# Spreading the inverse softmax sums of a cross-attention over 128 partitions: through memory for all units but the last

### Which function is being tuned?

```python
x = x + self_attention(layernorm(x))            # LSTM, Gaussian windows
...
q = (Q @ WQ).reshape(N, ql, HEADS, DK)          # Q = layernorm(x)
k = (K @ WK).reshape(N, kl, HEADS, DK)          # K = V = context, kl = 1500
v = (V @ WV).reshape(N, kl, HEADS, DV)
compat = jnp.einsum('nqhk,nlhk->nhql', q, k) / math.sqrt(DK)
weights = jax.nn.softmax(compat, axis=3)
attn = jnp.einsum('nhqk,nkhv->nqhv', weights, v).reshape(N, ql, HEADS * DV)
x = x + attn @ WO + bO
...
x = x + expert_ffn(layernorm(x))                # 4 experts of width 512, routed by argmax
```

### What was edited?

The inverses of units 0 to 6 are stored from `recips` to a row in memory by the sync engine's queue, and read back from there into all 128 partitions of `sum_recip`. The row holds the four inverses of a partition side by side, so `take_u` reads them with a step of 4 elements. `take_u` comes 5 slots after the sums in place of 3, and the feed-forward part of the first half starts 2 slots later. Unit 7 keeps its way over TensorE and ScalarE.

```diff
+        recip_mem = nc.dram_tensor("recip_mem", (2, max(NQ)), F32).ap()
...
-        F = UNITS // 2 * CH + WEIGH_LAG + 4
+        F = UNITS // 2 * CH + WEIGH_LAG + 6
...
+            for n in range(UNITS - 1):
+                QB = NQ[unit(n)[0]] // 4
+                kept_row = recip_mem[n % 2:n % 2 + 1, 0:4 * QB]
+                sp.wait_ge(s["recip_done"], n + 1)
+                sp.dma_start(kept_row.rearrange("o (p i) -> (o p) i", i=4), recips[0:QB, n % 2, :]).then_inc(s["recip_out"], 16)
+                sp.wait_ge(s["recip_out"], 16 * (n + 1))
+                need(sp, "u_taken", n)
+                sp.dma_start(sum_recip[:, 0:4 * QB], kept_row.to_broadcast((D, 4 * QB))).then_inc(s["recip_home"], 16)
...
                 need(pe, "maxed", (CH - 1) * (n + 1))
-                need(pe, "recip_copied", n - 1)
+                need(pe, "recip_done", n - 1)
...
-                need(pe, "u_taken" if e % 2 else "recip_copied", UNITS - 1 + e // 2)
+                if e == 2:
+                    need(pe, "recip_copied", 1)
+                else:
+                    need(pe, "u_taken" if e % 2 else "recip_done", UNITS - 1 + e // 2)
...
-                if k - 1 in SUMS_AT:
-                    spread_recip(SUMS_AT[k - 1])
...
-            spread_recip(UNITS - 2)
             expert(0, 0)
             sums(UNITS - 1)
             expert(0, 1)
             spread_recip(UNITS - 1)
...
-                if k - 2 in SUMS_AT:
-                    copy_recip(SUMS_AT[k - 2])
                 beside(k, 2)
-            copy_recip(UNITS - 2)
             copy_recip(UNITS - 1)
...
-                need(dve, "recip_copied", n + 1)
+                if n < UNITS - 1:
+                    need(dve, "recip_home", 16 * (n + 1))
+                else:
+                    need(dve, "recip_copied", 1)
...
+                    inverses = sum_recip[:, 0:NQ[h]].rearrange("p (n t i) -> p i n t", i=4, t=T[h])
+                    m = v.tensor_tensor(u_sum[:, :, b * T[h]:(b + 1) * T[h]].rearrange("p (i n) t -> p i n t", i=4),
+                                        u_ps(n).rearrange("p (i n t) -> p i n t", i=4, t=T[h]), inverses, ALU.mult)
...
-                if k - 3 in SUMS_AT:
-                    take_u(SUMS_AT[k - 3])
+                if k - 5 in SUMS_AT:
+                    take_u(SUMS_AT[k - 5])
...
-            take_u(UNITS - 2)
             select(0, 0)
             invert_sums(UNITS - 1)
+            take_u(UNITS - 2)
             select(0, 1)
             take_u(UNITS - 1)
```

More of the change, by code:

```diff
@@ L169, in decoder_layer @@
             "bO_added q_ps q_hi_done q_lo_done "
-            "scored copied maxed turned max_found spread subbed prob_done prob_added weighted tail_added sums_ps recip_done recip_spread recip_copied u_taken projected x2_done "
+            "scored copied maxed turned max_found spread subbed prob_done prob_added weighted tail_added sums_ps recip_done recip_out recip_home recip_spread recip_copied u_taken projected x2_done "
             "bo_added beta_added logit_ps route_step b1_in b1_hi b1_lo routed chosen_ps chosen_done bias_ps bias_done expert_ps selected "
@@ L473, in query @@
                     need(pe, "q_lo_done", 4 + max(which - 1, 0))
-                    need(pe, "recip_copied", which % 2 * 2)
+                    need(pe, "recip_done", which % 2 * 2)
                 for n in range(4):
@@ L771, in copy_recip @@
             def copy_recip(n):
-                need(act, "recip_spread", n + 1)
+                need(act, "recip_spread", 1)
                 need(act, "u_taken", n)
@@ L1072, in take_u @@
                 h, b = unit(n)
-                need(dve, "recip_copied", n + 1)
+                if n < UNITS - 1:
+                    need(dve, "recip_home", 16 * (n + 1))
+                else:
+                    need(dve, "recip_copied", 1)
                 need(dve, "weighted", CH * (n + 1))
                 need(dve, "projected", h)
-                v.tensor_tensor(u_sum[:, :, b * T[h]:(b + 1) * T[h]], u_ps(n).rearrange("p (n t) -> p n t", n=H),
-                                sum_recip[:, 0:NQ[h]].rearrange("p (n t) -> p n t", n=H), ALU.mult).then_inc(s["u_taken"], 1)
+                if n < UNITS - 1:
+                    inverses = sum_recip[:, 0:NQ[h]].rearrange("p (n t i) -> p i n t", i=4, t=T[h])
+                    m = v.tensor_tensor(u_sum[:, :, b * T[h]:(b + 1) * T[h]].rearrange("p (i n) t -> p i n t", i=4),
+                                        u_ps(n).rearrange("p (i n t) -> p i n t", i=4, t=T[h]), inverses, ALU.mult)
+                else:
+                    m = v.tensor_tensor(u_sum[:, :, b * T[h]:(b + 1) * T[h]], u_ps(n).rearrange("p (n t) -> p n t", n=H),
+                                        sum_recip[:, 0:NQ[h]].rearrange("p (n t) -> p n t", n=H), ALU.mult)
+                m.then_inc(s["u_taken"], 1)
             def add_attention(h):
```

### What did one profiled run look like?

How to read it: one execution, slowest core, us unless ns; L and a number is a source line. 1 busy time by engine, 2 the same in 40 slices (tenths; PEclk the granted TensorE clock), 3 DMA queues, 4 the chain that set the end, 5 groups by cost and what they waited for, 6 DMA issues and landing times.

```text
span 281.4 us, 4767 instructions; the slowest of 8 cores (275.1 to 281.4 us)
## 1 busy us (share of the span) xinstructions
PE 258.5 (92%) x1489; PEld 185.4 (66%) x1489; DVE 193.1 (69%) x544; ACT 144.7 (51%) x366; POOL 106.7 (38%) x127
## 2 busy tenths in 40 slices
PE   2669999998899999988899899999999999999993
PEld 2357788887586565756678677777766666556642
DVE  2476655535957999798666777866679668894445
ACT  3334554224735656663546667765467657841032
POOL 6200000020003553454453747566467657870101
PEclk9999999999957999999689999999999999999978
DMA  4994337300000000000000000000000000000000
GB/s 118 276 318 137 108 111 215 102 8 1 2 0 0 3 2 0 2 1 2 0 0 0 3 1 0 0 2 0 0 2 2 0 1 2 0 0 0 2 1 16
DMA packets 12700, 10.15 MB, mean 36 GB/s; under 512 B 590, under 2 KB 11646, under 8 KB 12675
## 3 DMA queue, kind: packets, MB, share of 16 engines
q1 hardware_dynamic: 12675, 9.84, 12.0%
HBM read 9.73 MB, written 0.11 MB: 35 GB/s over the span
## 4 chain that ended last, share of the span: by engine, by line
PE 76%; DVE 13%; issue 5%; ACT 2%; DMA 1%; POOL 1%; SPq 0%; DVEq 0%; POOLq 0%
PE ps L537 23%; PE ps L502 20%; PE ps L426 5%; PE ps L436 3%; DVE cell_parts L939 3%; PE ps L588 3%; DVE ring L1052 3%; PE ps L567 3%; PE ps L559 3%; PE ps L442 2%; PE ps L476 2%; PE ps L550 2%; PE ps L451 2%; PE ps L437 2%; DVE run_max L1037 2%
## 5 line engine op out<-in xcount | busy, mean ns | idle before, releaser
L384 POOL TENSOR_TENSOR prob_sum<-prob_sum,ring 125x416 f32<-125x416 f32 (+1 forms) x74 | 84.8, 1146 | 58.5 <-ACT ring L769 55.5
L537 PE MATMUL ps<-ring,ctx_nat 125*128 125x416 f32 (+1 forms) x192 | 88.2, 553 | 0.0
L765 ACT ACTIVATE ring<-ps 125x416 f32<-125x416 f32 (+1 forms) x96 | 51.9, 540 | 34.4 <-PE ps L537 15.3
L1052 DVE TENSOR_TENSOR ring<-ring,ps 125x480 f32<-125x480 f32 (+2 forms) x117 | 61.1, 531 | 0.1
L769 ACT ACTIVATE ring<-ring 125x416 f32<-125x416 f32 (+1 forms) x96 | 54.2, 570 | 5.3 <-DVE ring L1052 5.3
L502 PE MATMUL ps<-q_hi,ctxT_hi 128*125 128x416 f32 (+1 forms) x96 | 54.8, 571 | 1.7 <-DVE q_lo L1014 1.7
L1037 DVE TENSOR_TENSOR run_max<-run_max,ps 125x480 f32<-125x480 f32 (+2 forms) x77 | 45.2, 587 | 8.8 <-PE ps L502 7.8
L537 PEld LDWEIGHTS ps<-ring,ctx_nat 125*128 125x128 f32 x192 | 36.5, 195 | 8.9 <-issue 4.5
L502 PE MATMUL ps<-q_lo,ctxT_hi 128*125 128x416 f32 (+1 forms) x96 | 36.6, 381 | 0.0
L502 PE MATMUL ps<-q_hi,ctxT_lo 128*125 128x416 f32 (+1 forms) x96 | 36.6, 381 | 0.0
L426 PEld LDWEIGHTS ps<-lstm_h,whh 22*20 22x20 f32 x448 | 17.0, 103 | 29.5 <-DVE lstm_h L946 26.2
(11 more groups left out here) (146 smaller groups left out, 316.9 us busy)
## 6 DMA issues: line engine op xcount, KB each, us to landing
ctx_nat<-ctx SPq DMA_DIRECT2D x4, 750.0 KB
ring<-ctxT SPq DMA_DIRECT2D x2, 750.0 KB, 9.4
w_sb<-w SPq DMA_DIRECT2D x1, 1024.0 KB, 12.7
ctx_nat<-ctxT SPq DMA_DIRECT2D x1, 750.0 KB, 11.2
u_sum<-ctxT SPq DMA_DIRECT2D x1, 750.0 KB, 12.9
ring<-wqT SPq DMA_DIRECT2D x1, 512.0 KB, 4.1
ring<-wkT SPq DMA_DIRECT2D x1, 512.0 KB, 5.8
ring<-wvT SPq DMA_DIRECT2D x1, 512.0 KB, 7.2
```

What stands on the lines that cost most here:

```text
L384: g.tensor_tensor(summed, kept(c - 1) if j == 1 else summed, kept(c), ALU.add).then_inc(s["prob_added"], 1)
L537: mm(u_ps(n), ctx_nat[unit(n)[1]][0:CR, j, :], kept(c), start=(j == 0), stop=(j == CH - 1)).then_inc(s["weighted"], 1)
L765: a(kept(c), score_ps(c), ACT.Copy).then_inc(s["copied"], 1)
L1052: m = v.tensor_tensor(kept(c)[:, cols], kept(c)[:, cols], ps[0:CR, max_ps(n), cols], ALU.subtract)
```

### How long did it take before?

| what | value |
|---|---|
| time, median of 3 runs | 282.87 us |
| span of the profiled execution, slowest core (core 6) | 281.4 us |
| spans of the 8 cores | 275.1 to 281.4 us |
| TensorE (PE) busy | 258.5 us, 92% |
| VectorE (DVE) busy | 193.1 us, 69% |
| ScalarE (ACT) busy | 144.7 us, 51% |
| GpSimd (POOL) busy | 106.7 us, 38% |
| PE's share of the chain that ended last | 76%, of it L559 3% |
| transfer of x to SBUF, 60 KB, issue to landing | 2.0 us |

### What did the forecast say?

TensorE, never idle for long from the second unit on, was taken as the bound. Seven spreads gave 6.1 us, less 0.4 us for waits, so 282.87 - 5.7 = 277.2 us, range 274.5 to 280.6.

### Faster or slower?

Change in run time: +3.4%.

The changed kernel takes 293.12 us (median of 4 runs, 291.33 to 293.72) against 283.31 us of the kernel before beside it: the ratio is 1.034, with a 95% interval of 1.030 to 1.039. It is slower by about 10 us, where 277.2 us was predicted.

A forecast was written before the change was run, and what follows sets the result against it.

The forecast's parts named there:

- Taking seven spreads from TensorE is worth 6.1 us: Spread of the inverse sums on TensorE: seven of eight serial, unhidden passes go, 7 x 0.87 = 6.1 us gained.
- The pair of transfers takes 4 to 5.5 us and fits the 6 us to its use: Store and one-row read between inverse and product: 4 to 5.5 us, just fitting some 6 us at five slots.
- The traffic runs on an idle queue: Store of 120 short pieces and read into 128 partitions follow each other on an idle queue, not on TensorE.
- The way to the other side: Pair takes about 8 us, VectorE stands 2 us, TensorE waits: 7 x 1.2 us lost, about 285 us; slower: chance 0.06.
- Most of the last 0.9 us in the tail is kept: Tail: unit 6's inverses ready at 253.2 us, home by about 258.4, so most of the last spread's 0.9 us remains.

### Why was the prediction wrong?

**The main cause.** The change took some 0.87 us of TensorE time from each of seven units (a unit is one half of one sequence) and gave VectorE a wait for two transfers in its place, which in five of the seven took longer than the distance to their use. The second transfer, which reads one row of memory into 128 partitions, is what makes them long: with the same transfers, waits and places, but with the read taken from 128 different pieces of another tensor (the inverses left out), the kernel took 276.82 us, against 293.12 us of the changed kernel and about 283.5 us before. The read landed in 5.5 us (208 KB) and 7.8 us (240 KB) on the changed kernel's slowest core, by median, and in 3.0 and 3.5 us from the other source; VectorE's waits for it were 12.4 to 15.9 us on the eight cores, and 1.1 to 2.3.

**"Taking seven spreads from TensorE is worth 6.1 us": right, and a little low.** With nothing in their place (the division left out for seven units) the kernel took 275.79 us, 7.8 us below the 283.55 us of the kernel before beside it. TensorE bounded these slots. The 7.8 us also hold what the later product, the later feed-forward part and the seven copies less on ScalarE are worth, which was not taken apart.

**"The pair of transfers takes 4 to 5.5 us and fits the 6 us to its use": this is the step that failed, by the size of the pair.** The distance was as thought: from the issue of the store to where VectorE stood ready for the product there were 5.8 to 6.5 us in units 2 to 5. The pair was sized from a load of 60 KB in 2.0 us. The store took 1.3 to 2.8 us on core 2 and up to 5.0 on others; the read, four times the bytes of that load and all from one row, took 5.2 to 8.0 us on core 2. Together they took 7.7 to 9.3 us there in the last five units, and 7.1 to 9.8 over all cores. The first two units show the other side within the same kernel: the distance was 8.7 and 10.5 us, the pair took 6.6 to 9.7 us, and no core waited over 0.2 us. The Trainium skill ("DMA: Bandwidth & Descriptors", section on the anatomy of one DMA) gives for a transfer about 2.0 us plus its bytes over 436 GB/s, there for the GpSimd path; the estimate by that is 2.6 us for 240 KB. The reads from 128 pieces agree at their best (2.6 us for 240 KB); for the read of one row the measurement decides, 4.8 to 7.8 us by core in the changed kernel, two to three times that.

**"The traffic runs on an idle queue": right.** With a store and a read made beside the kernel before in six units, three of the reads from the one row and three from 128 pieces, and no product waiting for them, it took 283.28 us, 0.9995 of the kernel before.

**The way to the other side was the right one, at half its price.** It said that the pair takes 8 us, that VectorE stands about 2 us before each of seven products, with the maxima and subtractions queued behind, and that each costs 1.2 us: 8.4 us lost, 285 us in all. VectorE's standing was priced well (14 us; it was 14.7 us on the slowest core, in five places of up to 3.6 us). What it did to the time was not: the changed kernel lies 17.3 us above the one with nothing in the spreads' place. One thing left out is that TensorE comes back slow. At one such place it was busy 0.26 of 2 us and then ran 3 us at a granted clock of 0.52. The kernel with the quick read, from the 128 pieces, has the same 1433 matmuls: on its slowest core they are busy for 253.3 us of a span of 275.3 us, so idle for 22.0. The changed kernel has them busy for 258.6 of 291.8 us, so idle for 33.2. Of the 16.5 us between the spans 11.2 are idle time and 5.3 are matmuls that ran longer.

**Where the time went.** TensorE forms the softmax sums at the end of each unit. From the sums of unit 2 to those of unit 6 the eight cores need 86.0 us on average before, 95.3 after the change and 82.9 with the quick read. From the sums of unit 6 to the end of the last projection it is 12.9, 17.2 and 12.6 us.

**The distance.** With the product taken 9 slots (the work on one chunk of context rows each) after the sums in place of 5, and the feed-forward part 4 slots later, the changed kernel took 278.37 us, 0.984 of the kernel before, though its reads were as long on the slowest core (6.6 and 7.1 us). The one wait left, 2.9 us there, was in the tail, where the distance is 4.1 us as in the changed kernel. So the way over memory is not itself a loss; it has to be hidden. The later feed-forward part alone gave 293.96 us (290.45 to 297.67), though it too made the way to one product longer and brought the waits down to 4.4 to 9.2 us; what it adds beside the later product is not settled.

**"Most of the last 0.9 us in the tail is kept": wrong.** The prediction had the inverses of unit 6 home 5.2 us after they are ready; on core 2 it was 7.7 us. From the sums of unit 6 to the end of the last projection the changed kernel needs 17.2 us on average of the cores, and 12.9 with unit 6 back on TensorE, as before. With that unit put back the whole kernel took 285.49 us; 4.3 of the 7.6 us are this tail, and 2.6 lie in the stretch before it, whose code is the same in both and whose difference is not explained.

**What stays open.** The reads of the two sources differ in two things at once: one repeats a row and the other doesn't, and that row was stored just before and lies in a tensor of its own. Which of them makes it slow was not taken apart.

### What carries over to other kernels?

A short step on the bounding engine can be given to the DMA queue, whose traffic cost nothing here, but only if its use lies further away than the slowest landing, over all cores and runs, and not than the landing of another transfer of other size and source. Measure the very transfers first, beside the kernel and with nobody waiting: that showed 3.3 to 7.1 us for the read here, by core. Measure the way to the use at each place too, and not as a count of slots: it was 4.1 us in the tail and 10.5 us in the second unit. And price a wait that reaches TensorE at more than its length: the projection behind the last wait took 5.12 us in place of 3.75.

### What did the runs show of the hardware?

- One row of 1,664 or 1,920 bytes read into 128 partitions landed in 3.3 to 7.1 us beside the kernel before, by core and size, and pieces of the same size and number from 128 places in 2.5 to 4.8 us; on each of the eight cores the one row was slower for either size.
- The same read in the same kernel differed between cores: medians of 4.8 to 7.8 us for 240 KB over the eight cores.
- From the issue of the store to that of the read that waits for it there were 1.3 to 5.0 us with 104 pieces of 16 bytes (162.53 to 167.54 us on core 6 of the changed kernel) and 1.3 to 4.6 us with 120 pieces (232.13 to 236.70 us on core 1).
- The same 32 matmuls of the last projection took 5.12 us at a granted clock of 0.72, behind the wait, and 3.75 us at 1.00.
- VectorE's product with one operand read at a step of 4 elements took 0.88 us and more in place of 0.58 to 0.66; the run without any delivery had it too, and was the fastest of all. What the step costs in the kernel's time was not measured alone.
